# Block-scaled weights of a transformer layer: normalised values written to their final place, the bend's constant moved between engines, and new orders on every queue

## The edit

The normalised values of gate and up pieces are written by N straight into `wgu`, in the place and layout from which the products read them, and all later steps work there in place; `values`, `like` and `each` give the layouts. A `raw` slot is free for the next load after N, where it was free after W. The kinds are dealt anew: P goes from 2 to 6 pieces, Q from 8 to 2, K from 4 to 5, D from 1 to 2, and O stays at 2, so that ScalarE adds the constant for thirteen pieces (it was eight) and GpSimd for two (it was eight). `sums`, `wsh_raw` and a copy of the two index columns now live in PSUM. The orders of the loads and of all four engines are new.

```diff
@@ -131,41 +131,42 @@
     return np.array(cols)
 
 
-KINDS = "PQQQOQQQKPKQOKQDK"
+KINDS = "PQKDPOPDQPPPKOKKK"
 NON_D = [u for u in range(NU) if KINDS[u] != "D"]
 SLOTS = (5, 3, 1)
 
 LOADS = """
-    piece0 piece1 first rows piece2 late piece3 piece4 piece5 piece6 wk piece7 piece8 wq piece9 wv piece10 piece11
-    wo piece12 piece13 wkk wqq wvv piece14 wout piece15 piece16
+    piece0 piece1 first piece2 late piece3 piece4 rows piece5 piece6 wk wq piece7 piece8 wv piece9 piece10 wo
+    piece11 piece12 wkk wqq piece13 piece14 wvv wout piece15 piece16
 """
 
 
 PE_ORDER = """
-    prime ctx@1 pair0@0 M0 M1 fill104@1 biask@2 biasq@1 M2 k xdft@2 ks@0 M3 q M4 biasv@2 corr@1 M5 v wT@0 ab@1 M6
-    ot0@0 ot1 y0@2 y1 pair1@1 M7 xT@1 M9 y2 sdT@0 kk@1 qq@0 M11 norm@1 vv@2 qT@0 kvT@2 t0@0 z@1 M12 pair2@2 t1@0
-    fill212@2 t2@2 t3@1 xq0@0 xq1@2 M14 gu0 gu1 t4@0 t5@5 hT0@7 t6@6 t7@0 t8@7 dn0@5 dn1 dn2 hT1@4 t9@6 t10@0 dn3
-    dn4 dn5
+    prime ctx@0 pair0@1 fill119@2 biask@2 M0 M1 xdft@1 biasq@0 k ks@2 q fill210@1 corr@2 biasv@1 M4 v wT@2 ab@1 M5
+    ot0@2 ot1 y0@0 y1 pair1@1 M6 xT@1 M8 y2 sdT@1 kk@2 qq@0 M9 M10 fill301@1 norm@2 vv@0 qT@2 kvT@1 M11 z@0 t0@2
+    pair2@1 t1@2 M13 fill412@1 t2@0 xq0@2 xq1@1 fill502@2 gu0 gu1 t3@0 hT0@6 t4@5 t5@4 t6@7 dn0@0 t7@5 dn1 hT1@4
+    t8@7 t9@6 dn2 dn3 t10@4 dn4 dn5
 """
 
 ACT_ORDER = """
-    L0@1 A0 B0 A1 L1@0 sd0 ctx eye warmexp A2 L2@1 L3@0 A3 A4 xn k B4 xdft ks A5 L4@1 A6 L5@0 O4 lags exp L6@1 A7 wT
-    v warmsqrt A8 B8 ot A9 L7@0 B9 L9@1 xT sd1 x0 A10 sdT A11 B10 kk sq0 L11@0 qq sq1 root qT A12 L12@1 B12 t0 O12
-    sd2 t1 a0@1 x1 A13 t2 t3 A14 L14@0 xq0 B13 xq1 A15@0 warmsilu g0 A16 B16 a1@2 g1 t4 hT0 t5 t6 t7 a2@2 hT1 t8 t9
-    t10
+    A0 L0@0 sd0 B0 L1@1 eye warmsilu A1 A2 ctx xn A3@0 A4 k xdft ks B2 A5 B4 L4@0 B5 lags L5@1 exp A6 wT v A7@0
+    warmsqrt ot A8 B6 O5 L6@0 L8@1 sd1 A9 xT A10 sdT x0 B9 B10 L9@1 L10@0 A11 kk qq sq0 sq1 root A12 B11 L11@1 qT
+    B12 A13 L13@1 t0 B13 sd2 x1 A14 a0@0 O13 t1 B14 warmexp t2 xq0 xq1 A15 B15 A16 B16 g0 a1@2 g1 hT0 t3 t4 a2@2 t5
+    t6 t7 hT1 t8 t9 t10
 """
 
 DVE_ORDER = """
-    R0 C0 V0 R1 C1 V1 statsa0 statsa1 R2 C2 V2 lna0 lna1 R3 C3 R4 C4 V3 lna2 lna3 V4 W0 W1 lna4 lna5 R5 R6 lna6 C5
-    V5 W2 R7 C6 V6 R8 W3 C7 V7 prod0 prod1 spec0 C8 spec1 R9 topk0 topk1 C9 V8 topk2 topk3 topk4 topk5 V9 W5 o0 o1
-    R10 C10 V10 W6 R11 statsb0 statsb1 lnb6 lnb0 lnb1 C11 lnb2 V11 lnb3 lnb4 lnb5 lnb7 R12 C12 W7 W9 R13 V12 norm1
-    norm C13 norm2 norm3 V13 norm4 W11 norm5 kv aT R14 R15 z C14 statsc0 C15 statsc1 R16 lnc6 lnc0 lnc1 r0 V14 c0 v0
-    n0 lnc3 lnc2 C16 lnc4 lnc5 lnc7 s0 d0 m0 V15 V16 W14 S15 T15 u0 r1 c1 v1 n1 s1 d1 m1 u1 r2 c2 v2 n2 s2 d2 m2 out
+    R0 C0 V0 R1 C1 V1 statsa0 statsa1 R2 lna0 lna1 C2 lna2 V2 R3 lna3 lna4 C3 R4 V3 C4 lna5 V4 lna6 R5 C5 W0 S3 V5
+    T3 W1 R6 R7 prod0 prod1 ind spec0 C6 spec1 C7 V6 R8 topk0 topk1 V7 W4 topk2 C8 topk3 topk4 topk5 V8 R9 o0 o1 R10
+    C9 S7 V9 T7 R11 statsb0 statsb1 C10 lnb6 lnb0 lnb1 V10 C11 lnb2 lnb3 lnb4 W6 lnb5 lnb7 R12 W8 C12 V11 R13 V12
+    R14 C13 C14 V13 W9 V14 norm1 norm norm2 norm3 norm4 norm5 W10 kv aT W11 R15 z statsc0 statsc1 lnc6 lnc0 lnc1 r0
+    c0 v0 n0 lnc3 lnc2 lnc4 C15 lnc5 lnc7 s0 d0 m0 V15 R16 C16 V16 u0 r1 c1 v1 n1 s1 d1 m1 u1 r2 c2 v2 n2 s2 d2 m2
+    out
 """
 
 POOL_ORDER = """
-    N0 N1 B1 N2 N3 B2 N4 B3 N5 N6 B5 B6 N7 N8 N9 B7 N10 S8 T8 N11 W4 B11 S10 W8 N12 T10 W10 N13 W12 N14 N15 B14 S13
-    N16 T13 S16 W13 W15 T16 W16
+    N0 N1 N2 B1 N3 N4 N5 S2 T2 N6 N7 N8 W2 W3 N9 B8 N10 N11 W5 N12 N13 N14 W7 S12 T12 W12 N15 W13 S14 N16 S15 T14
+    W14 T15 S16 T16 W15 W16
 """
 
 
...
-        sums = sb("sums", [P, 2, HH])
-        wsh_raw = sb("wsh_raw", [HEADS, SEQ])
...
+        wsh_raw = early_home[0:HEADS, 144:208]
+        sums = early_home[:, 208:224].rearrange("p (a h) -> p a h", h=HH)
+        ind, nind = early_home[:, 240:242], early_home[:, 242:244]
...
         def blocks(ap):
             return ap.rearrange("p (b e) -> p b e", e=QB)
 
-        def scaled(u):
+        def gate_up(u):
+            return wgu[:, :, u * PCOLS:(u + 1) * PCOLS]
+
+        def values(u):
+            return gate_up(u) if u < NGU else blocks(piece(u))
+
+        def like(u, ap):
+            return ap.rearrange("p (a b) -> p a b", b=PCOLS if u < NGU else QB)
+
+        def each(u, per_block):
             if u < NGU:
-                return wgu[:, :, u * PCOLS:(u + 1) * PCOLS].rearrange("p e c -> p c e")
-            return blocks(piece(u))
+                return per_block[:, u, :].unsqueeze(1).broadcast_to([P, QB, PCOLS])
+            nb = piece_width(u) // QB
+            return per_block[:, u, 0:nb].unsqueeze(2).broadcast_to([P, nb, QB])
 
         def halves(u):
             return piece_width(u) // 512
...
             for what, i in stages(LOADS):
                 if what == "piece":
                     if i >= NRAW:
-                        name, value = written(i - NRAW)
-                        sp.wait_ge(s[name], value)
+                        sp.wait_ge(s["pool_norm"], i - NRAW + 1)
                     at = (i - NGU) * JOB
                     src = w_gate_up[i] if i < NGU else w_down[:, at:at + piece_width(i)]
                     sp.dma_start(piece(i), src).then_inc(ld_raw[i % NRAW], 16)
...
             for st, i in stages(POOL_ORDER):
                 if st == "N":
                     pool.wait_ge(s["dve_rcp"], i + 1)
-                    pool.tensor_tensor(blocks(piece(i)), blocks(piece(i)), per_block(rcp[:, i, :], i),
+                    nb = piece_width(i) // QB
+                    dst = gate_up(i).rearrange("p e c -> p c e") if i < NGU else values(i)
+                    pool.tensor_tensor(dst, blocks(piece(i)), rcp[:, i, 0:nb].unsqueeze(2).broadcast_to([P, nb, QB]),
                                        ALU.mult).then_inc(s["pool_norm"], 1)
                 elif st == "B":
                     pool.wait_ge(s["act_bend_p"], numbered("PKQOU", i))
                     pool.tensor_scalar(shape(i), shape(i), 1.0, GRID, ALU.mult, ALU.add).then_inc(s["pool_grid"], 1)
                 elif st == "S":
                     pool.wait_ge(s["act_grid"], numbered("PKO", i))
-                    pool.tensor_tensor(piece(i), piece(i), shape(i),
+                    pool.tensor_tensor(values(i), values(i), like(i, shape(i)),
                                        ALU.add).then_inc(s["pool_shift"], 1)
                 elif st == "T":
                     pool.wait_ge(s["pool_shift"], numbered("K", i))
-                    pool.tensor_tensor(piece(i), shape(i), piece(i),
+                    pool.tensor_tensor(values(i), like(i, shape(i)), values(i),
                                        ALU.subtract).then_inc(s["pool_round"], 1)
                 elif st == "W":
                     if KINDS[i] == "K":
                         pool.wait_ge(s["act_out"], numbered("OU", i))
                     else:
                         pool.wait_ge(s["dve_round"], numbered("D", i))
-                    pool.tensor_tensor(scaled(i), blocks(piece(i)), per_block(scl[:, i, :], i),
+                    pool.tensor_tensor(values(i), values(i), each(i, scl),
                                        ALU.mult).then_inc(s["pool_w"], 1)
 
         @block.scalar
...
                             act.wait_ge(s["pe_round"], numbered("PQOU", v))
                         else:
                             act.wait_ge(s["pool_round"], numbered("K", v))
-                    act.activation(shape(i), piece(i), ACT.Square, scale=BEND).then_inc(s["act_bend_p"], 1)
+                    act.activation(like(i, shape(i)), values(i), ACT.Square, scale=BEND).then_inc(s["act_bend_p"], 1)
                 elif st == "B":
                     act.wait_ge(s["act_bend_p"], numbered("PKQOU", i))
                     act.activation(shape(i), shape(i), ACT.Copy, bias=GRID).then_inc(s["act_grid"], 1)
                 elif st == "O":
                     act.wait_ge(s["pe_round"], numbered("PQOU", i))
-                    act.activation(piece(i), laid(i), ACT.Copy).then_inc(s["act_out"], 1)
+                    act.activation(values(i), like(i, laid(i)), ACT.Copy).then_inc(s["act_out"], 1)
                 elif st == "L":
                     act.wait_ge(s["pool_norm"], i + 1)
                     before = slot_before[st, i]
                         act.wait_ge(s[name], value)
                     else:
                         act.wait_ge(s["pe_prime"], 1)
-                    act.activation(laid(i), piece(i), ACT.Copy, scale=-1.0).then_inc(s["act_lay"], 1)
+                    act.activation(like(i, laid(i)), values(i), ACT.Copy, scale=-1.0).then_inc(s["act_lay"], 1)
                 elif st in ("A", "a"):
-                    data = piece(i) if st == "A" else tokens_part(i)
+                    data = values(i) if st == "A" else tokens_part(i)
+                    bend = bent(st, i, piece_width(i) if st == "A" else data.shape[1])
                     act.wait_ge(s[("dve_norm_x", "pool_norm")[st == "A"]], i + 1)
```

(28 more changed lines are left out.)

## What the kernel has to compute

```python
x = x + xattn(layernorm(x), ctx)     # FFT autocorrelation over time, top 4 lags, softmax, rolled values, Wo
x = x + attn(layernorm(x))           # q/|q| * sum_t(k/|k| * v), W_out
x = x + ffn(layernorm(x))

def fp4_quant_dequant(x):            # BLOCK = 16 along the last axis
    xb = x.reshape(shape[:-1] + (shape[-1] // BLOCK, BLOCK))
    scale = jnp.maximum(jnp.max(jnp.abs(xb), axis=-1, keepdims=True) / 6.0, 1e-12)
    xn = xb / scale
    idx = jnp.searchsorted(_MID, jnp.abs(xn))       # nearest of 0, .5, 1, 1.5, 2, 3, 4, 6
    return (_GRID[idx] * jnp.sign(xn) * scale).reshape(shape)

def fp4_linear(x, w):
    return einsum('bsk,nk->bsn', fp4_quant_dequant(x), fp4_quant_dequant(w))

def ffn(x):
    return fp4_linear(silu(fp4_linear(x, w_gate)) * fp4_linear(x, w_up), w_down)
```

## Where the time went without the edit

| what | value |
|---|---|
| measured time, median of 2 runs | 112.73 us (112.63 to 112.84) |
| profiled execution | 111.5 us, span of its slowest core 109.4 us, cores 105.6 to 109.4 us |
| busy share PE, DVE, ACT, POOL | 73%, 68%, 55%, 63% |
| DVE busy in 20-30, 30-40, 40-50, 50-60 us | 9.90, 9.60, 8.70, 9.12 us |
| granted TensorE clock in the same stretches | 0.83, 0.72, 0.94, 0.74 |
| chain that ended last, by engine | PE 43%, DVE 28%, DMA 11%, ACT 5% |
| reduction of a piece's blocks (DVE) | 1215 ns each, reciprocal 546 ns |
| normalising a piece (POOL) | 1936 ns each |
| adding the constant to a piece | POOL 1047 ns, ACT 1047 ns |

### Its profile

The page is one execution under the profiler, slowest core; times in us unless marked ns, Lnnn a source line. Parts: engine busy times, 40 slices in busy tenths (PEclk is TensorE's granted clock), DMA queues, the critical chain, the costliest instruction groups (busy, mean ns, idle before and its releaser), DMA issues.

```text
span 109.4 us, 2496 instructions; the slowest of 8 cores (105.6 to 109.4 us)
## 1 busy us (share of the span) xinstructions
PE 80.2 (73%) x1011; PEld 49.6 (45%) x1016; DVE 74.1 (68%) x140; ACT 60.4 (55%) x95; POOL 68.7 (63%) x48
## 2 busy tenths in 40 slices
PE   4205079498771998769599997978858999589990
PEld 1004027144321346443335264538744998468660
DVE  0486579999999897978998077689802557643501
ACT  5008991399773628993746307536991715138150
POOL 3067374968497376599999999009599903992000
PEclk9999999769997559999955799589995899999999
DMA  3979999999999999999966000000000000000001
GB/s 90 309 191 300 297 352 330 309 343 318 340 324 318 312 337 334 339 350 313 328 193 211 3 0 0 6 0 0 0 6 0 6 6 6 6 0 0 0 6 48
DMA packets 4046, 18.13 MB, mean 166 GB/s; under 512 B 450, under 2 KB 578, under 8 KB 3010
## 3 DMA queue, kind: packets, MB, share of 16 engines
q1 hardware_dynamic: 4036, 17.98, 51.9%
HBM read 17.85 MB, written 0.13 MB: 164 GB/s over the span
## 4 chain that ended last, share of the span: by engine, by line
PE 43%; DVE 28%; DMA 11%; issue 8%; ACT 5%; SPq 3%; DVEq 0%
PE banks L851 12%; DMA raw<-in_w_gate_up 11%; PE banks L1020 10%; DVE wgu L623 8%; DVE banks L584 6%; PE banks L1055 5%; PE banks L884 4%; PE banks L1043 3%; PE banks L894 3%; PE banks L841 2%; SPq L402 2%; DVE sdind L715 1%; DVE rcp L614 1%; DVE pbd L733 1%; SPq L404 1%
## 5 line engine op out<-in xcount | busy, mean ns | idle before, releaser
L422 POOL TENSOR_TENSOR raw<-raw,rcp 128x1024 f32<-128x1024 f32 (+1 forms) x17 | 32.0, 1884 | 16.2 <-DVE rcp L614 15.9
L584 DVE TENSOR_REDUCE banks<-raw 128x64 f32<-128x1024 f32 (+1 forms) x17 | 19.9, 1183 | 7.3 <-DMA raw<-in_w_gate_up 7.3
L547 ACT ACTIVATE banks<-raw 128x1024 f32<-128x1024 f32 x12 | 12.2, 1019 | 10.3 <-POOL raw L422 6.2
L532 ACT ACTIVATE vb<-raw 128x1024 bf16<-128x1024 f32 (+1 forms) x16 | 16.2, 1019 | 1.4 <-POOL raw L422 1.4
L623 DVE TENSOR_TENSOR wgu<-banks,scl 128x1024 f32<-128x1024 f32 x8 | 14.9, 1898 | 0.0
L884 PE MATMUL banks<-vb,plus 128*128 128x512 bf16 x19 | 8.1, 497 | 8.3 <-ACT minus L522 4.3
L1020 PE MATMUL banks<-wgu,wqq 32*64 32x192 f32 (+1 forms) x512 | 11.3, 324 | 1.4 <-issue 1.3
L1020 PEld LDWEIGHTS banks<-wgu,wqq 32*64 32x64 f32 x512 | 10.0, 138 | 3.2 <-issue 2.9
L429 POOL TENSOR_TENSOR raw<-raw,vb 128x1024 f32<-128x1024 f32 (+1 forms) x4 | 7.6, 1888 | 4.8 <-ACT vb L535 4.7
L426 POOL TENSOR_SCALAR vb<-vb 128x1024 bf16<-128x1024 bf16 x8 | 8.4, 1047 | 3.2 <-ACT vb L532 2.7
L442 POOL TENSOR_TENSOR raw<-raw,scl 128x1024 f32<-128x1024 f32 (+1 forms) x4 | 6.8, 1714 | 5.6 <-ACT raw L538 5.5
(11 more groups left out here) (150 smaller groups left out, 135.8 us busy)
## 6 DMA issues: line engine op xcount, KB each, us to landing
raw<-in_w_gate_up SPq DMA_DIRECT2D x11, 512.0 KB, 12.8
raw<-in_w_down SPq DMA_DIRECT2D x5, 512.0 KB, 17.0
w_first<-in_Wk SPq DMA_DIRECT2D x1, 1024.0 KB, 16.5
w_first<-in_Wq SPq DMA_DIRECT2D x1, 1024.0 KB, 20.8
w_first<-in_Wv SPq DMA_DIRECT2D x1, 1024.0 KB, 24.1
wo<-in_Wo SPq DMA_DIRECT2D x1, 1024.0 KB, 19.3
wkk<-in_Wkk SPq DMA_DIRECT2D x1, 1024.0 KB, 19.2
wqq<-in_Wqq SPq DMA_DIRECT2D x1, 1024.0 KB, 21.4
```

The source lines that it names most:

```text
L422: pool.tensor_tensor(blocks(piece(i)), blocks(piece(i)), per_block(rcp[:, i, :], i), ALU.mult).then_inc(s["pool_norm"], 1)
L532: act.activation(shape(i), piece(i), ACT.Square, scale=BEND).then_inc(s["act_bend_p"], 1)
L547: act.activation(laid(i), piece(i), ACT.Copy, scale=-1.0).then_inc(s["act_lay"], 1)
L584: return mark(dve.tensor_reduce(dst, blocks(data), AX_X, ALU.max, apply_absolute_value=True))
```

## Forecast, written ahead of the run

VectorE, 87 to 99% busy from 20 to 60 us, then a row of small steps, mostly TensorE, was taken as the bound; minus 5, minus 3.5 and plus 0.5 gave minus 8, so 105.0 us, range 102.0 to 109.0.

## Measured

Change in run time: -2.4%.

The changed kernel takes 110.51 us (median of 11 runs) beside 112.82 us (10 runs) for the kernel before, a ratio of 0.980. In some runs the cores of one die have a lower granted clock than the others, and over the runs without that the ratio is 0.9763, with a 95% interval of 0.9697 to 0.9829. So the kernel is faster, and whether by more than 2% is not settled. Forecast were 105.0 us and a range of 102.0 to 109.0. In the profiled execution the spans of the cores were 102.3 to 107.4 us (before: 105.6 to 109.4), and it took 109.47 us.

What follows compares the result with a forecast made beforehand.

Steps and rivals of the forecast that it cites:

- Fourier products 4.5 us earlier: Early part on VectorE: 2.7 us from shorter final multiplies ahead, about 2 us from a reduction and two reciprocals moved behind.
- Five us ahead at the third layer norm: Earlier products 4.5, mask multiply minus 0.8, piece 7's roundings plus 0.5, bias-row multiply minus 1.4, two PE fix-ups plus 1.1.
- Minus 3.5 us ahead of the gate product: Feed-forward start, 78.56 to 84.02 us: piece 14 no longer needs PE, the rest is elsewhere, so 3.5 us go.
- Little for a slower clock: Whole kernel: from the sum of minus 8 us only little was taken off for a slower clock.
- Plus 0.5 us for one more transpose of down after the up product: The tail: one more transpose there was to cost 0.5 us.
- The strongest way to end not faster: GpSimd, with nine final multiplies and five own roundings, falls behind; pieces 5, 7 and 12 hold up products, about 112 us.
- The sum: Whole kernel: minus 5 at the third norm, minus 3.5 at feed-forward start, plus 0.5 in the tail, minus 8 us.

## Afterwards

### Why the prediction had the sign right and the size wrong

**The main cause of the measured outcome.** The change brings the attention part about 6 us forward, and the stretch from the token transposes to the end of the up product gives 1.9 us of that back, mainly through instruction fetches of TensorE. Two causes of the gain are shown by runs, and both are VectorE's: final multiplies of 1206 ns instead of 1898 ns, and four tiny multiplies whose operands moved to PSUM. With the new layout alone, the kernel before went from 113.5 to 110.9 us. With the small operands back in SBUF, the changed kernel took 112.7 us, not 110.5. No run separates the new kinds and orders, and a higher clock ahead of the third norm (0.95 to 1.00 on the cores, where it was 0.86 to 0.98) has its share in the 6 us too. The give-back was shown by removing 60 instructions early in TensorE's queue: the stretch fell from 20.2 to 16.8 us and the kernel to 107.7 us. With 60 instructions put back that do almost no work, it was 19.9 us and 111.2 us.

**Fourier products 4.5 us earlier.** This was forecast from shorter multiplies ahead of them and from steps moved behind them. They came 4.05 us earlier (32.60 to 28.55). The price taken for an unstrided multiply, 1.22 us, held at 1.21. With the new layout alone they came 2.25 us earlier.

**Five us ahead at the third layer norm.** It was 6.1 us (69.52 to 63.44), so this number came out near for reasons that are in part others. The forecast priced the mask multiply and the bias row's multiply, and left out the multiply of the lag weights (1440 to 273 ns) and the one for the key's norm (664 to 280 ns in the profiled executions, 1661 with the operands back in SBUF). The clock also helped: 0.95 to 1.00 before the transposes, where it had been 0.86 to 0.98. The prices of the tiny multiplies vary from kernel to kernel, 872 to 1598 ns for the bias row's. What they wait for is seen in the trace: before the change a GpSimd instruction was under way at the start of each of the four on all eight cores, and each multiply ended within 0.1 us after that instruction. The Trainium skill, page "SBUF — State Buffer", section "SBUF: two separate sides", says that VectorE in a 2-port mode or with two SBUF inputs and GpSimd hold a shared port pair one at a time, and the other waits for the whole instruction. These runs agree: with an operand in PSUM the same multiplies took 192 to 283 ns and no longer ended with GpSimd's instruction, the bias row's 0.64 us ahead of it.

**Minus 3.5 us ahead of the gate product: this step failed first.** The forecast took the bend, the lay, the bend constant and the fix-up of piece 14 from the chain of one core, 4.4 us in sum, and subtracted 3.5 of it as if they stood in a row of their own. But the bend and the lay ran while TensorE was still at the token transposes (78.41 to 80.77 us on that core), and the last copy of x has to be done before the gate product anyway, since its banks are those of the transposes. From the transposes' start to the gate product the median core took 4.83 us before and 4.66 us after, a gain of 0.2. From the last transpose to the gate product it was 2.5 us before and 0.8 after, a gain of 1.7, and a stop of 0.9 to 1.65 us inside the transposes took back nearly all of it. The most that was to be had is seen with the stop gone: 3.34 us from the transposes' start, a gain of 1.5.

**Nothing was reckoned for instruction fetches: the second failure.** In the dense stretch TensorE uses 256 instructions in about 2.5 us, and the stops after them of up to 1.7 us show that the next 256 are not there yet: each of these stops ended 1.2 to 1.6 us after a 16 KB packet of the instruction queue was over. The kernel before had stops of 1.0 us too, but the change moved the boundaries, so that one fell 8 transposes before their end and another 16 products before the end of the up product, where the last had been followed by 100. The first held up the last copy of x, and after it the granted clock fell to 0.50 at the start of the gate product. Gate and up product went from 13.5 to 15.4 us: 1.4 of these 1.9 us are longer stops (1.6 to 3.0 us by the medians of the cores). "Little for a slower clock" was no failure of its own, as the mean clock in the two products was 0.89 before and 0.90 after on the median core; what the lower level cost shows only beside the execution without it, where TensorE worked for 10.8 us in the two products, not 12.4. The Trainium skill, page "Runtime: NRT & Kernel Launch", section "Instruction fetch mechanics", says that instructions come in blocks of 16 KiB, 256 of them, fetched while the block before is run, and that the cost of a boundary is "mostly hidden". The block size agrees with 8 fetches in 0.13 MB; the hiding does not hold here, with 3.0 us of stops in the two products.

**Plus 0.5 us for one more transpose of down after the up product.** At the full clock TensorE's tail after the up product went from 10.1 to 11.15 us, plus 1.05. The sign was right and the size half of it.

**The strongest way to end not faster** was GpSimd falling behind, so that late pieces hold up the products, at about 112 us. On no core did TensorE wait for GpSimd between the start of the gate product and the end of the program. But GpSimd's busy time grew by 3.4 us (68.7 to 72.1), where 1.5 were reckoned, as its multiplies in place in the weights cost 2.37 us, not 1.99, and it came onto the chain of waits, with 16% of it, from 27.6 to 45.4 us. No run here took that work away, so how much it holds up is open.

**The sum.** Forecast were minus 5, minus 3.5 and plus 0.5, which is minus 8. Measured on the median core were minus 6.1 to the transposes' start, minus 0.2 to the gate product and plus 1.9 in the products. With plus 1.05 for the tail that makes minus 3.3, and the mean of the eight cores at the output add is minus 3.1 (104.85 to 101.71). The metric is the slowest core, and its gain was smaller still, 2.3 us in the medians of the runs, as the cores spread over 5.1 us in the profile after (102.3 to 107.4) and over 3.8 before. That wider spread goes with the clock in this execution: the slowest core after, at 107.4 us, had a mean granted clock of 0.935, and the fastest 0.983.

### What to carry to other kernels

Before subtracting a row of the chain, look at what the engine behind it was still doing in that time: only the part that outlasts it can be gained. In a stretch of many short TensorE instructions, count them, loads and products alike: where a block of 256 ran out within a stage whose result the next one waited for, stops of 0.9 to 1.65 us and a granted clock of 0.50 behind them followed here, and 60 instructions more or fewer far ahead in the queue moved the boundary. If a tiny VectorE operation takes over a microsecond while GpSimd is busy, try its operand in PSUM.

### What the runs showed that was not expected

- Fifteen fill products (whose results nobody reads), put in ahead of TensorE's first fix-ups, cost 2.8 us in the measured time (110.5 against 107.7; 1.4 us on the median core) through where their 60 instructions move the later ones. Their own time, some 5 us (the 38 products of 19 fills took 6.33 us on core 5), falls mostly where TensorE waits: with them the first fix-up starts 1.1 us later (17.66, not 16.58), and the Fourier products no later (28.55 and 28.87).
- The same instruction stream has a stop in the transposes or not, depending on when TensorE gets there: with the small operands in SBUF, six of eight cores reached them at 75 us or later and had none, and the two that came at 71 us had one of 0.99 and 1.18 us. The trace shows the fetch: on the six its packet began 2.0 to 3.2 us ahead of the transposes, on the two 1.0 us after their start. What starts a fetch was not isolated; behind each of the 186 stops the next packet began 1.0 us or more after TensorE went on, which fits that a fetch begins once the block before it is entered.
- The stops and the lower clock do not add up. The changed kernel had stops of 3.0 us at a clock of 0.89 to 0.92 in one profile and of 2.2 us at 0.79 to 0.90 in another, and the stretch took 20.2 us both times. In the kernel before, two cores at full clock had stops of 2.2 and 2.5 us, and one at 0.80 had 0.6. So a wait of 1.1 us put in ahead of the gate product can't be said to have shortened the stops; with it the products ended 1.0 us later.
- With 4 fills and 30 tiny products the third norm comes at 66.4 us, where the changed kernel has it at 63.4 and 63.8. This is not explained: the mean clock ahead of the transposes was 0.87 to 0.95 there, and 0.95 to 1.00 with the fills, but it was 0.95 to 1.00 with 4 fills alone too, where the third norm came at 65.0 us.
